# Gate and up products on the high half of a split input before the wait for its low half (gated cross-attention and MoE block, one core)

## The chip, the cores and the metric

The kernel runs on one core of a Trainium2 chip. Its time is the device time of one execution, in microseconds (us), as the median of the runs shown. The engines are TensorE (PE, with its weight loads PEld), VectorE (DVE), ScalarE (ACT), GpSimd (POOL) and SyncE (SP, which only issues transfers here).

## The reference, cut to what matters

```
x = x + tanh(g_xattn) * cross_attention(layernorm(x), ctx)        # 64 batches of 128 tokens, width 128
z = layernorm(x)                                                   # second norm
xf = layernorm(z) * ln_w + ln_b                                    # 8192 tokens x 128
logits = xf @ router_w                                             # 8 experts, top 1
shared = (silu(xf @ sh_gate) * (xf @ sh_up)) @ sh_down             # inner width 256
routed = for the token's expert e, with its score s:
         (silu(s*xf @ gate_w[e]) * (s*xf @ up_w[e])) @ down_w[e]
out = x + tanh(g_ffn) * (z + routed + shared)
```

## The kernel before

Every product with the gate and up weights is made of three matmuls that add up in one PSUM bank. Input and weights are split in a high part of reduced precision and a low part that holds the rest, and the bank gets high input x low weights, high input x high weights and low input x high weights. The input's high part `xf_hi` and its full value `xfT` are written by two activations of ScalarE, one after the other, from the bank that holds the transposed tokens (L496 and L497 in the first stage, L664 and L665 in the second). The low part `xf_lo` is their difference, a subtraction of VectorE that needs both (`xf_rest`, L819, in the first stage, `xf_rest2`, L1104, in the second).

**First stage.** The 64 batches go in 16 groups of four (a group is 512 tokens), two groups to a round of the loop over c. The order of the work on each engine is written out by hand, in one program for each engine, and the engines meet at semaphores alone. One round on TensorE holds the attention of two groups (context transposes L1174, scores L1185, values L1197, transposes of the probabilities L1205, attention L1213) and between them the feed-forward work of groups that are one or two rounds older: `z_transposes` (L1225), `shared_gate_up` (L1242), `logits` (L1252), `ranks` (L1259, L1262), `shared_down` (L1278). `shared_gate_up(g, m)` makes half m (128 of 256 columns) of gate and up for group g: three matmuls of 512 columns into the gate bank, which then signals `s_gate`, and three into the up bank, which then signals `s_gus`. ScalarE takes the gate bank through Silu (`shared_silu`, L504, after a table load L603 and before one at L620), VectorE multiplies the result with the up bank (`shared_hidden`, L828), and the half's banks are free for a later group when that is done (`s_hs`). In a round an odd group's half 0 comes right after the context transposes, and `z_transposes` of the next group stands behind it; an even group's half 0 comes ahead of the scores. The token rows are sorted by expert through DRAM (POOL's indirect transfers, L403).

**Second stage.** The 71 sorted tiles of 128 tokens go in 36 pairs n. In its loop TensorE does `z_transpose(c)` (L1356), `gate_and_up(c-1)` (L1379: three matmuls for each of the two tiles, gate and up together in one bank of 512 columns, here with the tokens as weights of the array), `hidden_transposes(c-2)` (L1394) and `down_products(c-3)` (L1406). ScalarE's Silu is L676, VectorE has L1104 (`xf_rest2`), L1113, L1122 and L1129, the last of which makes the results that POOL stores with two indirect transfers for each pair (L442). Ahead of the loop stand the last pieces of the first stage, mixed with `z_transpose(0)`, `z_transpose(1)` and `gate_and_up(0)`, and behind these `shared_down` of the last group, for which VectorE waits with `base` (L838).

Of the kernel before, what the change touches and what calls it, by code (L numbers as in the profile page):

```python
# [6 lines left out]
ACT = mybir.ActivationFunctionType  # L7
# [6 lines left out]
P = 128  # L14
# [11 lines left out]
def flamingo_kernel(nc, x, ctx_in, g_xattn, g_ffn, w_out, b_out, ln_w, ln_b, router_w,  # L26
# [3 lines left out]
    E, _, I = gate_w.shape  # L30
# [31 lines left out]
    with ExitStack() as stack:  # L62
        def sb(name, shape, dt=F32):
            return stack.enter_context(nc.sbuf_tensor(name, shape, dt))

        def sem(name):
            return stack.enter_context(nc.semaphore(name))
# [12 lines left out]
        lnw = sb("lnw", [P, 1])  # L80
        lnb = sb("lnb", [P, 1])
# [3 lines left out]
        gate_up_hi = sb("gate_up_hi", [P, E + 1, 2 * I], F32R)  # L85
        gate_up_lo = sb("gate_up_lo", [P, E + 1, 2 * I], F32R)
# [38 lines left out]
        xf_hi = sb("xf_hi", [P, 2, GROUP * P], F32R)  # L125
        xf_lo = sb("xf_lo", [P, 2, GROUP * P], F32R)
# [72 lines left out]
        s_zsq_a, s_zsq_b, s_zln, s_zroot0 = sem("s_zsq_a"), sem("s_zsq_b"), sem("s_zln"), sem("s_zroot0")  # L199
        s_zroot02, s_zerr, s_zroot, s_zb, s_bs = sem("s_zroot02"), sem("s_zerr"), sem("s_zroot"), sem("s_zb"), sem("s_bs")  # L200
        s_z, s_zT_ps, s_xfT, s_xf_lo, s_lg = sem("s_z"), sem("s_zT_ps"), sem("s_xfT"), sem("s_xf_lo"), sem("s_lg")
        s_gate, s_gus, s_as, s_hs, s_dn = sem("s_gate"), sem("s_gus"), sem("s_as"), sem("s_hs"), sem("s_dn")
        s_base0, s_base0_final, s_base = sem("s_base0"), sem("s_base0_final"), sem("s_base")
        s_lmax, s_hit, s_rev, s_best = sem("s_lmax"), sem("s_hit"), sem("s_rev"), sem("s_best")
# [11 lines left out]
        t_zT_ps, t_xfT, t_xf_lo = sem("t_zT_ps"), sem("t_xfT"), sem("t_xf_lo")  # L216
# [10 lines left out]
        def chunk_banks(g, m, attn):  # L227


            if m == 0:  # L230
                return banks[5], banks[6]
            at = 2 * ((attn + (g % 2 == 0 and attn < PAIRS)) % 2)
            return b_attn[at], b_attn[at + 1]
# [7 lines left out]
        def zd_bank(g):  # L241
            return banks[3] if g == GROUPS - 1 else b_zd[g % 2]
# [3 lines left out]
        b_zT2, b_hT, b_dn2 = banks[7], banks[0], banks[1]  # L246
# [13 lines left out]
        def tiles_of(n):  # L260
            return TILES_USED - 2 * n if n == TILE_PAIRS - 1 else 2
# [194 lines left out]
        def _(act):  # L456
# [32 lines left out]
            def copy_xf(g):  # L489
                h = g % 2  # L490
                act.wait_ge(s_zT_ps, g + 1)
                if g >= 2:
                    act.wait_ge(s_gus, CHUNKS * (g - 1))
                if g >= 4:
                    act.wait_ge(s_lg, 2 * (g // 2 - 1))
                act.activation(xf_hi[:, h, :], zd_bank(g)[:, :], ACT.Identity, bias=lnb[:, :], scale=lnw[:, :])  # L496
                act.activation(xfT[:, g % 4, :], zd_bank(g)[:, :], ACT.Identity, bias=lnb[:, :], scale=lnw[:, :]).then_inc(s_xfT, 1)  # L497

            def shared_silu(g, m, attn):
# [91 lines left out]
            for c in range(1, PAIRS + 1):  # L591
# [9 lines left out]
                if pair_live(routed):  # L601
                    copy_xf(2 * routed)
                    act.preload_act_table_set("silu_and_others")  # L603
# [29 lines left out]
                if pair_live(routed):  # L633
                    copy_xf(2 * routed + 1)
# [5 lines left out]
            final = PAIRS - 1  # L640
            z_norm(2 * final)
            copy_xf(2 * final)
            roots(PAIRS + 1)
            act.preload_act_table_set("silu_and_others")
# [10 lines left out]
            def affine(n):  # L655
                h = n % 2
                act.wait_ge(t_zT_ps, n + 1)
                if n >= 2:
                    act.wait_ge(t_gu, 2 * (n - 1))
                else:  # L660

                    act.wait_ge(s_gus, CHUNKS * (GROUPS - 1 + n))
                cols = slice(0, P * tiles_of(n))
                act.activation(xf_hi[:, h, cols], b_zT2[:, cols], ACT.Identity, bias=lnb[:, :], scale=lnw[:, :])  # L664
                act.activation(xfT[:, h, cols], b_zT2[:, cols], ACT.Identity, bias=lnb[:, :],  # L665
                               scale=lnw[:, :]).then_inc(t_xfT, 1)

# [10 lines left out]

            shared_silu(2 * final + 1, 0, PAIRS)
            affine(0)  # L680
            shared_silu(2 * final + 1, 1, PAIRS)
            for c in range(1, TILE_PAIRS + 1):
                if live2(c):
                    affine(c)
                if live2(c - 1):
                    routed_silu(c - 1)
# [471 lines left out]
        def _(pe):  # L1158
# [69 lines left out]
            def shared_gate_up(g, m, attn):  # L1228
                h, k = g % 2, CHUNKS * g + m
                if k == 0:  # L1230
                    pe.wait_ge(s_gu_lo, 1)
                pe.wait_ge(s_xf_lo, g + 1)
                if k >= 2:
                    pe.wait_ge(s_hs, k - 1)
                if m == 1 and attn < PAIRS:
                    pe.wait_ge(s_n1T if h == 1 else s_ctxT, 2 * attn + 2)
                if m == 1 and attn == PAIRS:
                    pe.wait_ge(s_val, GROUPS)
                gate_bank, up_bank = chunk_banks(g, m, attn)
                for bank, at, signal in ((gate_bank, m * P, s_gate), (up_bank, I + m * P, s_gus)):  # L1240
                    for i, (xf, w) in enumerate(((xf_hi, gate_up_lo), (xf_hi, gate_up_hi), (xf_lo, gate_up_hi))):
                        last = pe.matmul(bank[:, :], w[:, E, at:at + P], xf[:, h, :], start=(i == 0), stop=(i == 2))  # L1242
                    last.then_inc(signal, 1)

            def logits(g):
                p = g // 2
# [45 lines left out]
            for c in range(1, PAIRS + 1):  # L1292
# [14 lines left out]
                if pair_live(late):  # L1307
                    logits(2 * late + 1)
                    shared_gate_up(2 * routed, 0, attn)
# [53 lines left out]

            def gate_and_up(n, experts):
                h = n % 2
                pe.wait_ge(t_xf_lo, n + 1)
                for i in range(tiles_of(n)):
                    tile = slice(i * P, (i + 1) * P)
                    if n >= 2:
                        pe.wait_ge(t_hid, 2 * n + i - 3)  # L1370
                    elif n == 1:
                        pe.wait_ge(s_as, CHUNKS * (GROUPS - 1) + 1)
                        pe.wait_ge(s_hs, CHUNKS * (GROUPS - 1) + 1)
                    elif i == 0:
                        pe.wait_ge(s_base, GROUPS - 1)
                    else:
                        pe.wait_ge(s_free, PAIRS + 1)
                    for k, (xf, w) in enumerate(((xf_hi, gate_up_lo), (xf_lo, gate_up_hi), (xf_hi, gate_up_hi))):
                        last = pe.matmul(b_gur[h][i][:, :], xf[:, h, tile],  # L1379
                                         w[:, bass.ds(experts[i], 1), :].rearrange("p a n -> p (a n)"),  # L1380
                                         start=(k == 0), stop=(k == 2))
                    last.then_inc(t_gu, 1)
# [86 lines left out]
```

## Time and profile before

| | |
|---|---|
| median of 3 runs | 336.81 us (336.62 to 338.1) |
| the profiled execution | 332.75 us, its span 331.0 us |
| busy share of the span: PE, PEld, DVE, ACT, POOL | 86%, 76%, 73%, 69%, 58% |
| first stage | about 0 to 207 us of the span |
| second stage | about 207 to 331 us |

A time of a row is counted from the first instruction of the span. PE busy is the time in which a matmul is in flight, and matmuls overlap; the spacing of the weight loads (PEld) tells better how fast they follow each other. A row of the timeline has the start, the duration, the engine, the line, the operation, what it writes and reads, the shapes, how many instructions are merged in the row, and, in brackets, how long the engine had been idle before it and what released it.

### The profile page before, as it was taken

The page shows a single profiled execution, that of the slowest core. Times are in us where ns is not written, and L with a number is a line of the kernel's source. Part 1 is how long each engine was busy: PE and PEld are TensorE (multiplying, and loading weights), DVE is VectorE, ACT ScalarE, POOL GpSimd, SP SyncE. Part 2 cuts the span into 40 slices and gives each one's busy share as a digit, 9 for nine tenths or more (in the row PEclk, how much of TensorE's full clock was granted, in tenths as well). Part 3 has the DMA queues.
Part 4 walks back from the last instruction along what each step waited for, and adds up shares of the span by engine and source line. Part 5 has one row for each costly group of instructions (what it writes and reads, how often), then busy time and mean ns, then how long its engine had stood idle before and what let it go on. Part 6 is the DMA issues. An engine that isn't in the chain of part 4 may idle for free. (4 is left out here: it accounts for less than half of the span.)

```text
span 331.0 us, 7726 instructions
## 1 busy us (share of the span) xinstructions
PE 284.1 (86%) x1999; PEld 250.3 (76%) x1999; DVE 241.9 (73%) x873; ACT 227.8 (69%) x548; POOL 192.7 (58%) x288
## 2 busy tenths in 40 slices
PE   0787797989988989979889869899999999979970
PEld 0576587978978978869779758787788988868860
DVE  3519569689698798796767985889777877757850
ACT  3377798787986996987988777656566666646610
POOL 3242142286585683883883736747677775576773
PEclk9999999999999999999999999999999999999997
DMA  7997022044052063021020216754545444254310
GB/s 147 255 334 185 4 62 64 0 116 138 3 152 101 2 188 95 1 88 43 34 82 18 104 50 198 206 189 130 139 128 141 136 130 132 76 145 132 96 43 6
DMA packets 37449, 35.52 MB, mean 107 GB/s; under 512 B 4870, under 2 KB 33801, under 8 KB 37408
## 3 DMA queue, kind: packets, MB, share of 16 engines
q1 hardware_dynamic: 31776, 22.38, 26.3%
q0 software_dynamic: 5344, 12.66, 10.9%
q8 instruction: 18, 0.29, 0.4%
q14 instruction: 23, 0.19, 0.2%
q10 hardware_dynamic: 288, 0.00, 0.0%
HBM read 21.18 MB, written 14.30 MB: 107 GB/s over the span
## 5 line engine op out<-in xcount | busy, mean ns | idle before, releaser
L442 POOL DMA_INDIRECT out<-gate_up,srow x71 | 73.4, 1033 | 35.4 <-issue 32.1
L403 POOL DMA_INDIRECT sorted_rows<-rows,pos x64 | 63.5, 992 | 24.6 <-issue 18.0
L380 POOL TENSOR_SCALAR n<-x_sb,root,x_bias 128x128 f32<-128x128 f32 x60 | 26.3, 452 | 55.6 <-DVE x_bias L730 55.6
L664 ACT ACTIVATE xf_hi<-bank,lnb,lnw 128x256 fp32r<-128x256 f32 (+1 forms) x36 | 20.3, 563 | 41.6 <-PE bank L1356 41.5
L1406 PE MATMUL bank<-down,probsT 128*128 x284 | 38.2, 277 | 1.4 <-DVE gate_up L1129 1.4
L676 ACT ACTIVATE act_s<-bank,srow 128x256 f32<-128x256 f32 x71 | 33.6, 474 | 5.1 <-PE bank L1379 4.6
L1406 PEld LDWEIGHTS bank<-down,probsT 128*128 128x128 f32 x284 | 34.6, 192 | 2.8 <-issue 2.8
L1242 PE MATMUL bank<-xf_hi,gate_up_lo 128*128 128x512 f32 x64 | 28.0, 437 | 9.5 <-DVE hid_s L828 7.5
L1113 DVE SCALAR_TENSOR_TENSOR n1T<-bank,srow,act_s 128x256 f32<-128x256 f32 x71 | 33.8, 483 | 2.8 <-ACT act_s L676 2.4
L391 POOL TENSOR_SCALAR rows<-x,base_scale,base_bias 128x128 f32<-128x128 f32 x56 | 25.0, 458 | 16.9 <-DVE base_bias L812 16.7
L1379 PE MATMUL bank<-gate_up_lo,xf_hi 128*128 x71 | 31.2, 440 | 1.8 <-DVE xf_lo L1104 0.9
L1278 PE MATMUL bank<-down,hid_s 128*128 128x128 f32 x256 | 31.2, 275 | 0.0
L1278 PEld LDWEIGHTS bank<-down,hid_s 128*128 128x128 f32 x256 | 30.5, 192 | 0.8
L504 ACT ACTIVATE act_s<-bank 128x512 f32<-128x512 f32 x32 | 18.3, 595 | 18.5 <-PE bank L1242 18.4
L1104 DVE TENSOR_TENSOR xf_lo<-xfT,xf_hi 128x256 fp32r<-128x256 f32 (+1 forms) x36 | 15.1, 420 | 20.7 <-ACT xfT L665 20.6
L828 DVE TENSOR_TENSOR hid_s<-bank,act_s 128x512 f32<-128x512 f32 x32 | 21.5, 689 | 9.6 <-ACT act_s L504 6.6
L1379 PE MATMUL bank<-gate_up_hi,xf_lo 128*128 x71 | 28.1, 396 | 0.0
L1379 PE MATMUL bank<-gate_up_hi,xf_hi 128*128 x71 | 28.0, 394 | 0.0
L1242 PE MATMUL bank<-xf_lo,gate_up_hi 128*128 128x512 f32 x64 | 25.2, 394 | 0.0
L1242 PE MATMUL bank<-xf_hi,gate_up_hi 128*128 128x512 f32 x64 | 25.2, 394 | 0.0
L1122 DVE COPY probsT<-bank 128x512 f32<-128x512 f32 (+1 forms) x36 | 24.3, 674 | 0.3 <-PE bank L1394 0.3
L753 DVE SCALAR_TENSOR_TENSOR x<-bank,row_inv,x_sb 128x128 f32<-128x128 f32 x64 | 18.0, 344 | 6.2 <-PE bank L1213 6.1
(145 smaller groups left out, 697.5 us busy)
## 6 DMA issues: line engine op xcount, KB each, us to landing
srow<-sorted_rows SPq DMA_DIRECT2D x71, 129.0 KB, 2.1
x_sb<-in_x SPq DMA_DIRECT2D x16, 256.0 KB, 3.7
ctx_sb<-in_ctx SPq DMA_DIRECT2D x16, 240.0 KB, 4.4
sorted_rows<-filling SPq DMA_DIRECT2D x9, 129.0 KB
out<-gate_up,srow POOLq DMA_INDIRECT x71, 2.4
gate_up<-in_L_ffn_gate_w SPq DMA_DIRECT2D x1, 1024.0 KB, 7.6
gate_up<-in_L_ffn_up_w SPq DMA_DIRECT2D x1, 1024.0 KB, 10.1
sorted_rows<-rows,pos POOLq DMA_INDIRECT x64, 2.9
```

What stands on the lines that cost most here:

```text
L380: last = pool.tensor_scalar(n1[:, h, j, :], x_sb[:, g % X_RING, j, :], root[:, q % 2, t:t + 1], x_bias[:, q % 2, t:t + 1], ALU.mult, ALU.add)
L391: last = pool.tensor_scalar(rows[:, at + j, BASE:BASE + H], x1[:, slot, j, :], base_scale[:, slot, j:j + 1], base_bias[:, slot, j:j + 1], ...
L403: pool.indirect_dma_start(out=scratch, out_offset=bass.IndirectOffsetOnAxis(ap=pos[:, p % 2, t:t + 1], axis=0), in_=rows[:, GROUP * slot + ...
L442: pool.indirect_dma_start(out=out_rows, out_offset=bass.IndirectOffsetOnAxis(ap=srow_i[:, slot, i, TOKEN:TOKEN + 1], axis=0), in_=res[:, n ...
L676: act.activation(act_r[:, i], b_gur[h][i][:, 0:I], ACT.Silu, scale=srow[:, slot, i, SCORE:SCORE + 1]).then_inc(t_act, 1)
L828: dve.tensor_tensor(hid_s[:, g % 2, m, :], chunk_banks(g, m, attn)[1][:, :], act_s[:, m, :], ALU.mult).then_inc(s_hs, 1)
L1113: dve.scalar_tensor_tensor(hid_r[:, h, i], b_gur[h][i][:, I:2 * I], srow[:, slot, i, SCORE:SCORE + 1], act_r[:, i], ALU.mult, ALU.mult).th ...
L1122: dve.tensor_copy(hidT_r[:, h, 0:tiles, :], b_hT[:, 0:tiles * I].rearrange("p (i m) -> p i m", i=tiles)).then_inc(t_hT, 1)
L1242: last = pe.matmul(bank[:, :], w[:, E, at:at + P], xf[:, h, :], start=(i == 0), stop=(i == 2))
L1278: last = pe.matmul(zd_bank(g)[:, j * H:(j + 1) * H], hid_s[:, h, m, j * P:(j + 1) * P], down[:, E, m, :], start=(m == 0), stop=(m == CHUNK ...
L1379: last = pe.matmul(b_gur[h][i][:, :], xf[:, h, tile], w[:, bass.ds(experts[i], 1), :].rearrange("p a n -> p (a n)"), start=(k == 0), stop= ...
L1406: last = pe.matmul(b_dn2[:, i * H:(i + 1) * H], hidT_r[:, h, i, m * P:(m + 1) * P], down[:, bass.ds(experts[i], 1), m, :].rearrange("p a n ...
```

## The change

Both producers of `xf_hi` signal a semaphore of their own, `s_xf_hi` in the first stage and `t_xf_hi` in the second. Products wait for that one first. In the first stage half 0 of a group runs its two high-input matmuls for gate, then the two for up, then waits for `s_xf_lo`, then runs the low-input matmul for gate and the one for up. Half 1 keeps its order. In the second stage the order within a tile becomes high x low, high x high, low x high, and the wait for `t_xf_lo` stands ahead of the third matmul of a pair's first tile.

```diff
-                act.activation(xf_hi[:, h, :], zd_bank(g)[:, :], ACT.Identity, bias=lnb[:, :], scale=lnw[:, :])
+                act.activation(xf_hi[:, h, :], zd_bank(g)[:, :], ACT.Identity, bias=lnb[:, :], scale=lnw[:, :]).then_inc(s_xf_hi, 1)
...
-                act.activation(xf_hi[:, h, cols], b_zT2[:, cols], ACT.Identity, bias=lnb[:, :], scale=lnw[:, :])
+                act.activation(xf_hi[:, h, cols], b_zT2[:, cols], ACT.Identity, bias=lnb[:, :],
+                               scale=lnw[:, :]).then_inc(t_xf_hi, 1)
...
-                pe.wait_ge(s_xf_lo, g + 1)
+                pe.wait_ge(s_xf_hi, g + 1)
...
-                for bank, at, signal in ((gate_bank, m * P, s_gate), (up_bank, I + m * P, s_gus)):
-                    for i, (xf, w) in enumerate(((xf_hi, gate_up_lo), (xf_hi, gate_up_hi), (xf_lo, gate_up_hi))):
-                        last = pe.matmul(bank[:, :], w[:, E, at:at + P], xf[:, h, :], start=(i == 0), stop=(i == 2))
-                    last.then_inc(signal, 1)
+                if m == 0:
+
+                    for bank, at in ((gate_bank, 0), (up_bank, I)):
+                        pe.matmul(bank[:, :], gate_up_lo[:, E, at:at + P], xf_hi[:, h, :], start=True, stop=False)
+                        pe.matmul(bank[:, :], gate_up_hi[:, E, at:at + P], xf_hi[:, h, :], start=False, stop=False)
+                    pe.wait_ge(s_xf_lo, g + 1)
+                    for bank, at, signal in ((gate_bank, 0, s_gate), (up_bank, I, s_gus)):
+                        pe.matmul(bank[:, :], gate_up_hi[:, E, at:at + P], xf_lo[:, h, :], start=False, stop=True).then_inc(signal, 1)
+                else:
+                    for bank, at, signal in ((gate_bank, P, s_gate), (up_bank, I + P, s_gus)):
+                        pe.matmul(bank[:, :], gate_up_lo[:, E, at:at + P], xf_hi[:, h, :], start=True, stop=False)
+                        pe.matmul(bank[:, :], gate_up_hi[:, E, at:at + P], xf_hi[:, h, :], start=False, stop=False)
+                        pe.matmul(bank[:, :], gate_up_hi[:, E, at:at + P], xf_lo[:, h, :], start=False, stop=True).then_inc(signal, 1)
...
-                pe.wait_ge(t_xf_lo, n + 1)
+                pe.wait_ge(t_xf_hi, n + 1)
...
-                    for k, (xf, w) in enumerate(((xf_hi, gate_up_lo), (xf_lo, gate_up_hi), (xf_hi, gate_up_hi))):
+                    for k, (xf, w) in enumerate(((xf_hi, gate_up_lo), (xf_hi, gate_up_hi), (xf_lo, gate_up_hi))):
+                        if i == 0 and k == 2:
+                            pe.wait_ge(t_xf_lo, n + 1)
```

## Rows read from the trace of the kernel before

**Rows 1.** Windows: busy us (instructions) by engine, granted clock, DMA share, GB/s
```profile
80.00:100.00 20.00, 18.62 (x150) 16.97 (x150) 16.32 (x72) 17.24 (x46) 12.58 (x24) 1.00 0.29 89
260.00:280.00 20.00, 20.00 (x137) 17.84 (x137) 15.18 (x34) 12.36 (x28) 14.48 (x14) 1.00 0.46 131
```

**Rows 2.** Waits, whole span: who waited for whom, us, times, longest
```profile
PEld bank L1242 <- DVE xf_lo L819: 2.8, 7, 1.0
...
PE bank L1242 <- DVE xf_lo L819: 1.5, 1, 1.5
...
PE bank L1379 <- DVE xf_lo L1104: 0.9, 1, 0.9
```

**Rows 3.** Timeline around the products of group 0
```profile
31.09 1.86 PEld L1185 LDWEIGHTS bank<-ctxT,n1T 128*128 128x128 f32 x16
...
31.33 0.77 ACT L496 ACTIVATE xf_hi<-bank,lnb,lnw 128x512 fp32r<-128x512 f32 x1
...
33.78 0.68 DVE L819 TENSOR_TENSOR xf_lo<-xfT,xf_hi 128x512 fp32r<-128x512 f32 x1
34.58 0.19 PEld L1242 LDWEIGHTS bank<-xf_hi,gate_up_lo 128*128 128x128 f32 x1 [1.63 <-issue]
...
34.69 0.19 PEld L1242 LDWEIGHTS bank<-xf_hi,gate_up_hi 128*128 128x128 f32 x1
...
34.93 0.19 PEld L1242 LDWEIGHTS bank<-xf_lo,gate_up_hi 128*128 128x128 f32 x1
...
35.85 0.19 PEld L1242 LDWEIGHTS bank<-xf_hi,gate_up_lo 128*128 128x128 f32 x1
...
36.98 0.60 ACT L504 ACTIVATE act_s<-bank 128x512 f32<-128x512 f32 x1 [0.80 <-PE bank L1242]
```

**Rows 4.** Timeline around the products of an odd group, 7
```profile
117.25 0.19 PEld L1242 LDWEIGHTS bank<-xf_hi,gate_up_lo 128*128 128x128 f32 x1 [0.31 <-DVE xf_lo L819]
...
119.85 0.42 PEld L1225 LDWEIGHTS bank<-ident,rows 128*128 128x128 f32 x4 [1.37 <-ACT rows L558]
...
123.31 1.08 ACT L504 ACTIVATE act_s<-bank 128x512 f32<-128x512 f32 x2
```

**Rows 5.** Timeline around the products of an even group, 6
```profile
100.28 0.69 DVE L819 TENSOR_TENSOR xf_lo<-xfT,xf_hi 128x512 fp32r<-128x512 f32 x1
100.89 1.28 DVE L828 TENSOR_TENSOR hid_s<-bank,act_s 128x512 f32<-128x512 f32 x2
...
101.72 0.47 PE L1242 MATMUL bank<-xf_hi,gate_up_lo 128*128 128x512 f32 x1 [0.89 <-DVE hid_s L828]
...
102.69 0.60 ACT L504 ACTIVATE act_s<-bank 128x512 f32<-128x512 f32 x1 [1.02 <-PE bank L1242]
...
103.45 0.69 DVE L828 TENSOR_TENSOR hid_s<-bank,act_s 128x512 f32<-128x512 f32 x1
...
105.17 0.66 DVE L738 TENSOR_REDUCE neg_max<-bank 128x4 f32<-128x480 f32 x1 [0.23 <-PE bank L1185]
...
106.19 0.60 ACT L504 ACTIVATE act_s<-bank 128x512 f32<-128x512 f32 x1 [1.76 <-PE bank L1242]
```

**Rows 6.** Timeline where the second stage begins
```profile
207.36 0.41 DVE L1104 TENSOR_TENSOR xf_lo<-xfT,xf_hi 128x256 fp32r<-128x256 f32 x1
...
208.01 0.19 PEld L1379 LDWEIGHTS bank<-gate_up_lo,xf_hi 128*128 128x128 f32 x1 [1.11 <-issue]
...
209.28 1.98 PEld L1278 LDWEIGHTS bank<-down,hid_s 128*128 128x128 f32 x16
...
211.49 0.69 DVE L838 TENSOR_TENSOR rows<-bank,rows 128x512 f32<-128x512 f32 x1 [1.14 <-PE bank L1278]
```

**Rows 7.** Timeline of one pair in the middle of the second stage
```profile
250.48 0.43 DVE L1104 TENSOR_TENSOR xf_lo<-xfT,xf_hi 128x256 fp32r<-128x256 f32 x1 [0.69 <-ACT xfT L665]
...
252.09 0.19 PEld L1379 LDWEIGHTS bank<-gate_up_lo,xf_hi 128*128 128x128 f32 x1
```

**Rows 8.** Timeline, the store at which POOL has caught up
```profile
233.29 0.98 POOL L442 DMA_INDIRECT out<-gate_up,srow  x1 [1.25 <-DVE gate_up L1129]
```

More of the change, by code:

```diff
@@ L201, in flamingo_kernel @@
         s_z, s_zT_ps, s_xfT, s_xf_lo, s_lg = sem("s_z"), sem("s_zT_ps"), sem("s_xfT"), sem("s_xf_lo"), sem("s_lg")
+        s_xf_hi, t_xf_hi = sem("s_xf_hi"), sem("t_xf_hi")
         s_gate, s_gus, s_as, s_hs, s_dn = sem("s_gate"), sem("s_gus"), sem("s_as"), sem("s_hs"), sem("s_dn")
```

## The prediction

> **What bounds the kernel now.** I read the windows first. No engine is full in the first stage, where TensorE has a matmul in flight for 18.62 of 20 us and ScalarE works 17.24; in the second TensorE is busy in all of its 20 us and the others are not [rows 1]. So the first stage goes by a ring of waits between the engines, and the second by TensorE's own stream of instructions. The clock is 1.00 in both windows, so no part of this is about the clock [rows 1]. The chain that ended last says nothing here: it has only the last two stores.
>
> Then the list of waits, to see how much stands behind `xf_lo` at all. The reader is to see how little that is: 2.8 us in seven times, which include a longest of 1.0, then 1.5 and 0.9 in one time each [rows 2]. So 5.2 us is all that can be taken away at the place where it stands. The timeline then tells which of it sets the end, group by group. Four places are different.
>
> Group 0. Its high part is ready at 31.33 + 0.77 = 32.10 and TensorE is free at 31.09 + 1.86 = 32.95, but the low part comes at 34.46, because VectorE's program has the statistics of the next groups ahead of it. TensorE stands still until 34.58, 1.63 us [rows 3].
>
> Odd groups (six of them like the one shown: 1, 3, 5, 7, 9, 11). TensorE waits 0.31 us for the low part. Six times that and the one of 1.0 make the 2.8 us [rows 2, 4].
>
> Even groups. VectorE makes the low part by 100.97, but TensorE starts at 101.72, just after the first of two `hid_s` products of VectorE (L828, merged as 1.28 us from 100.89), which frees the banks [rows 5]. The row of waits counts a wait of 1.0 here for the low part; the matmul's own row names the right one. As VectorE's order has the low part ahead of that product, the low part never comes last there.
>
> Second stage. In the steady part the low part of a pair is made at 250.48 + 0.43 = 250.91 and the products begin at 252.09, 1.18 us later, and so on for pairs 9 to 26 and from 29 on [rows 7]. Only pair 0 has a wait, 1.11 us of idle weight loading ahead of 208.01, for a low part that is ready at 207.77 [rows 6].
>
> **The change part by part.** The signals added to the two activations, 16 and 36, cost nothing that I can place: both activations exist already, and the one after them on ScalarE starts 0.6 us later in any case.
>
> Group 0. Weight loads inside a block follow each other by 0.23 us (the seventh is at 35.85, which is 34.69 + 5 x 0.23), and the second comes 0.11 after the first [rows 3]. Four high products now run from 32.95 on, done with by 34, in the hole. The low part releases the fifth load at the time at which it now releases the first, 34.58; the sixth is at 34.69, and half 1 begins at 34.92 in place of 35.85: 4 x 0.23 = 0.93 us earlier. Does that reach the end? ScalarE waits for half 1's gate bank and stands idle for 0.80 us until 36.98; then come the table load, the roots and the softmax of the round, without a pause [rows 3]. Half 0's Silu comes 2 x 0.23 = 0.46 us earlier too, its end at about 35.7 is before half 1's gate at about 36.05, so it isn't late next. VectorE has its product of half 0 at about 35.7 and not 36.35, so the maxima for the softmax come 0.6 us earlier, and they had over 1 us to spare. So 0.93 us at this place, and all of the round behind it moves, because ScalarE sets it. I found no wait on a transfer between here and 207 us that could hold it back. Below, it could be 0.6 us if VectorE's chain is what decides; above, 1.6, the whole hole.
>
> Odd groups. The block begins 0.31 us earlier and its low products are no longer late, but behind it stands `z_transposes`, which waits 1.37 us for ScalarE's L558, and the gate bank is read only at 123.31, five us later, after a table load [rows 4]. ScalarE's work there needs nothing of this block. So 6 x 0.31 = 1.9 us goes into a longer wait at L1225: nothing.
>
> Even groups. Nothing starts earlier, and here is the cost. The gate bank's last product now stands behind two of the up bank's, so `s_gate` comes 2 x 0.23 = 0.46 us later, and ScalarE is waiting for it: its Silu is at 102.69 after 1.02 us of idling [rows 5]. It will be at 103.15. What is queued behind it on ScalarE is a tanh and two weight copies, and then the Silu of half 1, which now waits 1.76 us for its own gate bank at 106.19. That wait takes the 0.46. On VectorE the product at 103.45 comes 0.35 later, the next maximum moves by about 0.15, and the second one at 105.17 has 0.23 us of idling ahead of it for TensorE, which takes the rest [rows 5]. TensorE itself has the scores to do. So nothing, with covers of 1.76 and about 0.1 us; without ScalarE's cover it would be 0.46 for each of the six even groups 2 to 12, 2.8 us. For the last groups, 13 to 15, the same delay ends ahead of a ScalarE that is busy or that waits for later transposes.
>
> Pair 0. The wait at 208.01 is for a low part of 207.36 + 0.41 [rows 6]. TensorE is free for it about 1.1 us before 208.01, which is room for two high products and the few register instructions that find the expert. The third load then goes at 207.8 to 208.0 in place of 208.01 + 0.11 + 0.23 = 208.35, and the last product group, then `shared_down` at 209.28, comes 0.47 to 0.7 us earlier. I take 0.6. VectorE idles 1.14 us for just this `shared_down` until 211.49 [rows 6], with the first pairs' products queued behind it, so 0.6 passes on, and from there TensorE's stream sets the pace. POOL is the engine that could eat it: it stores a backlog from 221 us on. But at 233.29 it idles 1.25 us for a result [rows 8], some 0.9 more than its usual pause, so it has caught up and follows.
>
> Other pairs. No wait to take away. The wait added to the third load is for a low part that is 1.18 us old. TensorE's loads keep their number, as the weights are loaded for each product before and after: nothing. What if a wait in the middle of a block, though long fulfilled, keeps the next weight load from being drawn ahead? The row for a load that isn't drawn ahead is the 0.11 between the first and the second of a block [rows 3]. For 36 pairs that is 4.0 us, in a stage in which TensorE is full. Against it: a block's first load, which has a wait too, follows the load before it with no more than the usual spacing wherever the wait is fulfilled. I take nothing.
>
> The Trainium skill bears on this point, in "TensorE: Matmul & The Clock Gate", section "Part 2: What happens when you issue a matmul": weight loads can be pulled ahead of matmuls in flight, and one takes its columns divided by 1.2, in ns, so an estimate by that page is 107 ns for each load that is not. By that, 36 x 0.107 = 3.9 us would be lost; no row of before has such a wait in the middle of a block, so this case's trace neither confirms nor excludes it.
>
> Sum: 0.93 + 0.6 = 1.5 us less. The profiled execution's own time is 332.75 (span 331.0 and 1.75 around it), which would become 331.2. The median of the runs, 336.81, lies 4.1 above that execution, and what lies between I can't read from a profile, so I take the same 1.5 off it: **335.3 us**.
>
> **The rivals.** (a) Only one of the two gains arrives, the other being swallowed (VectorE's chain in round 2, POOL's or a transfer's wait in the second stage): 0.6 to 0.93 less, 336.0. For it: many engines meet at each place. Against: the idle times named above. (b) Nothing arrives, since both holes refill: 336.8. (c) Slower, by the later gate signal. Place: the Silu of the even groups' half 0. Price: 6 x 0.46 = 2.8, less 1.5, is 1.3 slower: 338.1. It decides from the point at which the 1.76 us on ScalarE, or the cover of 0.1 on VectorE's maxima, is used up; the latter is thin, but behind it there is only ScalarE's softmax, later than the table load. (d) The wait in the middle of a block exposes a load: 4.0 less 1.5, 339.3. (e) All of the 5.2 us counts: 331.6.
>
> That last one has a rule beside it. The Trainium skill, "Perfetto Trace Analysis", section "Identifying the Most-Contended Engine", says to take the busiest engine and go for its gaps; TensorE is that by the page of the profile (86%, weight loads 76%). The row against it is the 1.37 us at L1225, behind the odd blocks [rows 4].
>
> **How the numbers follow.** My forecast 0.58, with its own range of 334.8 to 335.8; (a) 0.15; (b) 0.10; (c) 0.08; (d) 0.04; (e) or a part of the odd groups' waits 0.05. A measurement of this kernel tells about 0.5%, 1.7 us, from no change, and my 1.5 lies close under it, so the forecast is split: 0.25 of its 0.58 beyond it, 0.33 within. With (e), and a little of the spread of the runs (0.4% between lowest and highest), faster is 0.34; slower has (c) by half and (d), 0.08; the rest is same, 0.58. The range leaves out (d), the outer side of (c) and (e): 334.2 to 337.6.
>
> **What the changed profile would show.** Right: four loads at about 33 to 34 us, the fifth at 34.6, the table load at 36.7 in place of 37.59; rounds of the same length as before (23 us from one odd block to the next); L1225's wait behind odd blocks up from 1.37 to about 1.7; the Silu of half 0 in even groups 0.46 later, of half 1 with 1.3 us of idling in place of 1.76; pair 0's `shared_down` 1.5 us earlier against the start of the span, and pairs of the same 2.95 us as 252.09 is from the next. Wrong: a round longer than before, pairs longer than before (d), or a first gain that is gone by group 1.

## The result: slower, and the clock fell

| | before | after |
|---|---|---|
| median, both on one chip, 18 runs each | 336.51 us (332.64 to 338.71) | 339.42 us (337.75 to 342.91) |
| profiled execution, its span | 332.75, 331.0 us | 338.14, 336.4 us |
| mean granted clock of the profiled execution | 0.993 | 0.960 |

The ratio is 1.0131, with a 95% interval of 1.01 to 1.0162: slower by 1.3%. The prediction was 335.3 us, with a range of 334.2 to 337.6, and 0.08 for slower. The measured time is outside it.

The first view is the clock. These are the core's line of the changed kernel, and the granted clock in its profile page, in tenths (9 is 90% or more), for 40 slices of 8.4 us:

```profile
core 0: 336.4 us, clock 0.960
```

```profile
PEclk9999999999987999979979798999999999999996
```

The profile page of before has a 9 in each slice from the first to the last but one. Here six slices in the middle have 7 or 8. A mean of 0.960 with only the levels 1.00 and 0.50 means that 2 x (1 - 0.960) x 336.4 = 26.9 us went by at half clock, 1.2 GHz in place of 2.4; in before it was 2 x 0.007 x 331.0 = 4.6 us. All of before's, and 6.4 us of the changed kernel's, lie in the pause at the end, where only the last stores are left and half clock costs nothing; the other 20.5 us lie in the middle. I call a drop to half clock a fall. All 18 executions of the changed kernel had a clock of 0.949 to 0.962.

The second view places the falls. Busy time and number of instructions (x) by windows of the changed kernel (us, PE, PEld, DVE, ACT, POOL, granted clock, DMA share, GB/s): first two whole rounds, from one odd block to the next, then the stretches at half clock.

```profile
69.90:92.90 23.00, 20.59 (x163) 18.88 (x162) 18.99 (x82) 19.33 (x51) 15.20 (x26) 1.00 0.31 90
92.90:118.20 25.30, 23.66 (x164) 21.45 (x162) 19.02 (x82) 19.36 (x51) 15.22 (x27) 0.87 0.28 83
...
97.90:104.73 6.83, 6.83 (x24) 5.79 (x24) 4.33 (x21) 3.52 (x7) 4.82 (x7) 0.50 0.46 139
145.69:149.10 3.41, 3.41 (x12) 2.72 (x12) 3.26 (x19) 3.06 (x5) 2.94 (x6) 0.50 0.15 56
169.58:172.99 3.41, 3.41 (x14) 2.83 (x12) 1.68 (x3) 3.18 (x5) 2.94 (x5) 0.50 0.08 28
190.06:193.47 3.41, 3.41 (x11) 2.72 (x12) 3.22 (x19) 1.35 (x4) 2.73 (x3) 0.50 0.35 119
207.13:210.54 3.41, 3.41 (x17) 3.32 (x16) 0.51 (x3) 0.81 (x3) 1.98 (x3) 0.50 0.75 224
```

The two rounds hold the same work (162 weight loads, 82 and 51 instructions on VectorE and ScalarE); the one with a fall in it is 2.3 us longer. The next question is what TensorE did ahead of a fall. The same odd group, 5, in the timelines of weight loads of both kernels (start, length, instruction, idle time before it and its releaser), before first:

```profile
94.11 0.19 PEld L1242 LDWEIGHTS bank<-xf_hi,gate_up_lo 128*128 128x128 f32 x1 [0.31 <-DVE xf_lo L819]
...
95.15 0.19 PEld L1242 LDWEIGHTS bank<-xf_lo,gate_up_hi 128*128 128x128 f32 x1
96.67 0.42 PEld L1225 LDWEIGHTS bank<-ident,rows 128*128 128x128 f32 x4 [1.33 <-ACT rows L558]
97.05 0.97 PEld L1252 LDWEIGHTS bank<-router,xfT 128*128 128x128 f32 x8
97.94 0.19 PEld L1242 LDWEIGHTS bank<-xf_hi,gate_up_lo 128*128 128x128 f32 x1
```

and after:

```profile
92.94 0.19 PEld L1245 LDWEIGHTS bank<-xf_hi,gate_up_lo 128*128 128x128 f32 x1
...
93.52 0.19 PEld L1246 LDWEIGHTS bank<-xf_hi,gate_up_hi 128*128 128x128 f32 x1
93.75 0.42 PEld L1249 LDWEIGHTS bank<-xf_lo,gate_up_hi 128*128 128x128 f32 x2
95.85 0.42 PEld L1227 LDWEIGHTS bank<-ident,rows 128*128 128x128 f32 x4 [1.68 <-ACT rows L559]
96.24 0.97 PEld L1263 LDWEIGHTS bank<-router,xfT 128*128 128x128 f32 x8
97.13 0.19 PEld L1252 LDWEIGHTS bank<-xf_hi,gate_up_lo 128*128 128x128 f32 x1
...
101.77 0.33 PEld L1246 LDWEIGHTS bank<-xf_hi,gate_up_hi 128*128 128x128 f32 x1
102.20 0.33 PEld L1245 LDWEIGHTS bank<-xf_hi,gate_up_lo 128*128 128x128 f32 x1
```

The idle 0.31 us ahead of the block is gone, and the wait behind it has become 1.68 in place of 1.33. Between the last load of the block and the first of half 1 TensorE has only that idle time, four transposes and eight matmuls of 8 columns (`logits`). I call this the thin stretch. It was 97.94 - 95.15 = 2.8 us and is now 97.13 - (93.75 + 0.23) = 3.15. The fall of this round begins at 97.90, 0.8 us after its end. Those at 145.69 and 169.58 begin just after the thin stretches of groups 9 and 11, whose half 1 starts at 145.51 and 169.20. The two at 190.06 and 207.13 lie where the stages meet: the first right behind sixteen matmuls of 8 columns in a row (L1263, with 0.74 us of idle time ahead of them), the second behind sixteen more (with 0.75 us) and the block that follows; between the two, TensorE stands idle for 3.1 us ahead of group 14's half 0, at 198.45. Neither is behind an odd group's thin stretch. While the clock is at half, loads of 512-column products follow each other by 0.43 us and not 0.23.

The third view is a ledger: when `shared_down` begins (L1278 before, L1289 after), in us from the start of the span, read from the trace of each kernel.

| | before | after | difference |
|---|---|---|---|
| groups 0, 1, 3 | 41.20, 60.29, 83.31 | 40.41, 59.48, 82.50 | -0.8 |
| group 5 (fall at 97.9) | 106.46 | 107.79 | +1.3 |
| group 7 | 129.51 | 130.81 | +1.3 |
| group 9 (145.7) | 152.57 | 154.57 | +2.0 |
| group 11 (169.6) | 175.59 | 178.27 | +2.7 |
| group 13 (190.1) | 195.46 | 199.71 | +4.25 |
| group 15 (207.1) | 209.28 | 214.56 | +5.3 |
| the span | 331.0 | 336.4 | +5.4 |

Until the first fall the change is ahead, as was predicted. Each later step of the ledger is a fall; without one (group 7, and the whole stage after 214) nothing is lost or gained.

One word on the numbers: a ratio compares only the executions of each kernel that lie within 1.5% of its fastest, a median takes all of them, so the table below gives both.

### The profile page after: what moved, and what is told of

It reads as the page before. It is cut to its first block and busy times, and to the rows that moved or that the text cites. A ratio compares the mean times of both kernels' runs of the same rounds, so it can differ in the third digit from the quotient of the medians.

```text
span 336.4 us, 7726 instructions
## 1 busy us (share of the span) xinstructions
PE 291.9 (87%) x1999; PEld 257.7 (77%) x1999; DVE 241.5 (72%) x873; ACT 228.1 (68%) x548; POOL 193.5 (58%) x288
## 5 line engine op out<-in xcount | busy, mean ns | idle before, releaser
L1289 PEld LDWEIGHTS bank<-down,hid_s 128*128 128x128 f32 x256 | 32.1, 200 | 0.9
L1289 PE MATMUL bank<-down,hid_s 128*128 128x128 f32 x256 | 32.6, 283 | 0.0
L505 ACT ACTIVATE act_s<-bank 128x512 f32<-128x512 f32 x32 | 18.3, 595 | 20.5 <-PE bank L1249 11.9
L1407 PEld LDWEIGHTS bank<-ident,n1T 128*128 128x128 f32 x142 | 17.5, 140 | 5.8 <-issue 0.6
L514 ACT ACTIVATE probs<-bank,neg_max 128x120 f32<-128x120 f32 x64 | 21.9, 367 | 0.0
L1407 PE MATMUL bank<-ident,n1T 128*128 128x128 f32 x142 | 21.5, 273 | 0.4 <-DVE probsT L1124 0.4
```

Of the source, the lines that this page charges most:

```text
L514: last = act.activation(probs[:, h, j, 0:K], b_attn[g % 4][:, j * K:(j + 1) * K], ACT.Exp, bias=neg_max[:, h, j:j + 1], accum_out=probs[:, ...
L1289: last = pe.matmul(zd_bank(g)[:, j * H:(j + 1) * H], hid_s[:, h, m, j * P:(j + 1) * P], down[:, E, m, :], start=(m == 0), stop=(m == CHUNK ...
L1407: last = pe.transpose(b_hT[:, at:at + P], hid_r[:, h, i, m * P:(m + 1) * P], ident[:, :])
```

## The experiments

Two theories stood after the result. **Clock:** the change makes the clock fall more often, by the longer thin stretch behind the odd groups' half 0. **Order:** the clock is a symptom, and the cost is in the change's own instructions (the later gate signal of the even groups, or the wait in the middle of a block). x1 to x4 ran on one chip, x5 to x8 on another, x9 to x11 on a third. An unused product is a matmul of 512 columns on weights whose result nothing reads.

| kernel | median us (lowest to highest, runs) | mean clock (range) | before on that chip, median | ratio, 95% interval |
|---|---|---|---|---|
| x1, before again | 337.12 (332.49 to 338.52, 12) | 0.978 (0.969 to 0.992) | 336.38 | 0.9968, 0.9926 to 1.001 |
| x2, odd groups alone | 341.17 (340.6 to 342.06, 6) | 0.960 (0.949 to 0.967) | 336.38 | 1.0129, 1.0088 to 1.0171 |
| x3, all but odd groups | 336.18 (333.7 to 340.66, 12) | 0.978 (0.968 to 0.983) | 336.38 | 0.9986, 0.9951 to 1.0021 |
| x4, change, 5 unused products | 336.93 (334.45 to 340.26, 12) | 0.978 (0.966 to 0.987) | 336.38 | 1.0029, 0.999 to 1.0068 |
| x5, change, all gaps filled | 333.57 (332.38 to 337.21, 12) | 0.988 (0.973 to 0.993) | 337.84 | 0.9978, 0.9925 to 1.003 |
| x6, before, all gaps filled | 336.17 (334.34 to 338.46, 12) | 0.987 (0.980 to 0.991) | 337.84 | 1.0002, 0.9956 to 1.0047 |
| x7, as x5, gate first | 334.23 (332.89 to 335.28, 12) | 0.987 (0.982 to 0.993) | 337.84 | 0.996, 0.9923 to 0.9998 |
| x8, change, 2 unused products | 337.51 (333.19 to 342.68, 12) | 0.976 (0.966 to 0.988) | 337.84 | 0.9993, 0.9942 to 1.0045 |
| x9, odd order, old wait | 337.83 (332.44 to 340.63, 12) | 0.981 (0.969 to 0.992) | 337.87 | 0.9939, 0.988 to 0.9997 |
| x10, before with less work | 342.96 (340.89 to 344.34, 6) | 0.947 (0.938 to 0.951) | 337.87 | 1.0207, 1.0137 to 1.0278 |
| x11, all but odd groups, filled | 335.32 (332.6 to 338.5, 12) | 0.985 (0.979 to 0.992) | 337.87 | 0.995, 0.9897 to 1.0003 |

**x1, before again.** No edit.

> The kernel before, unchanged, for the granted clock of each of its executions. Theory T (the clock): the profile of before at clock 0.993 was one of its best executions, and others have falls of the clock too, fewer than the changed kernel's 0.96: clocks of 0.97 to 0.99 and a median near 336.5 us. Rival U (the falls are due to the change alone): every execution stands near 0.993.

The kernel before has a clock of 0.969 to 0.992 over its executions, not the 0.993 of the execution whose profile the prediction was read from. The falls in x1's profile are fewer than the change's, two of 3.4 us at 194 and 204.5 us, where the stages meet, and none is behind an odd group. Over all executions of all kernels, each kernel with a level of its own, the time rises by 2.6 us for 0.01 less clock. The ratio of this unchanged kernel is 0.9968, so a ratio within 0.3% of 1 says nothing here.

Not all of the scatter is the clock. x1's profiled span is 4.5 us longer than before's. Of these, 0.8 to 0.9 are there by group 0, ahead of any fall, and stay to group 11; the two falls bring 2.9 by group 15; and 0.8 come in the second stage at full clock.

**x2, the odd groups alone, and x3, everything but the odd groups.** Other groups, and in x2 the second stage, stay as before; x3 has `g % 2 == 0` and the second stage changed. The cut is against the changed kernel.

```diff
-                pe.wait_ge(s_xf_hi, g + 1)
+                early = g % 2 == 1
+                pe.wait_ge(s_xf_hi if early else s_xf_lo, g + 1)
...
-                if m == 0:
+                if m == 0 and early:
...
```

> Only the half 0 blocks of odd groups start on the high part; all else as before. Theory T: this is the part that does the harm, since it moves 0.3 us of idling from ahead of the block to behind it, next to the wait of z_transposes, so that the stretch between two dense blocks grows from 2.6 to 3.0 us and the clock falls in it: clock near 0.96, and 3 to 5 us slower than before, 340. Rival S (the shift): the falls come from the shift of all later work by the gain at group 0; then this kernel is like before. Rival G (the later gate signal of even groups): like before.

> The whole change but for odd groups, whose half 0 keeps the old wait and order. Theory T: the two gains (group 0 and pair 0, together 1.5 us) without the harm: clock as before, 335.0 us. Rival S: clock near 0.96 and 339. Rival G: 338 or more.

x2 alone gives the loss and the clock of the whole change, x3 neither. x2's median is 4.8 us above before's, where the whole change's is 2.9 above: x2 lacks the two gains. x3 missed its 335.0: its time is that of before, and it doesn't show the 1.5 us. Weight loads of x2 around the same group, 5:

```profile
95.90 0.42 PEld L1250 LDWEIGHTS bank<-xf_lo,gate_up_hi 128*128 128x128 f32 x2
97.98 0.42 PEld L1227 LDWEIGHTS bank<-ident,rows 128*128 128x128 f32 x4 [1.66 <-ACT rows L559]
98.37 0.97 PEld L1264 LDWEIGHTS bank<-router,xfT 128*128 128x128 f32 x8
99.26 0.19 PEld L1254 LDWEIGHTS bank<-xf_hi,gate_up_lo 128*128 128x128 f32 x1
```

A thin stretch of 99.26 - 96.13 = 3.15 us, as in the change. The clock in 40 slices, x2 first and x3 behind it:

```profile
PEclk9999999999989979969999977999999999999996
```

```profile
PEclk9999999999999999999999959999999999999997
```

x2's clock falls in the rounds; x3's only near 195 us, where x1's does too. So the even groups' late gate signal and the second stage's wait don't bring the loss: both are in x3, which isn't slower. What is bad is in the odd groups, where no engine waits longer for what TensorE makes. Of Order, only their own order is left, which x9 tests.

**x9, the odd groups' new order with the old wait.** The same sequence of matmuls as x2's, but the block still begins when the low part is there. The rest is as before. The cut is against the changed kernel.

```diff
-                pe.wait_ge(s_xf_hi, g + 1)
+                early = g % 2 == 1
+                pe.wait_ge(s_xf_lo, g + 1)
...
-                if m == 0:
+                if m == 0 and early:
...
```

> Only half 0 of odd groups has the new order of its six products (gate signal late), but it still waits for the low part first, so it doesn't begin early. Theory T (the stretch of little work behind an early block lets the clock fall): as before, clock 0.975 to 0.982, 336 to 337.5 us. Rival (the order of the products or the later gate signal of odd groups does it): as with odd groups changed in full, clock 0.96, 341 us.

```profile
94.47 0.19 PEld L1246 LDWEIGHTS bank<-xf_hi,gate_up_lo 128*128 128x128 f32 x1 [0.30 <-DVE xf_lo L821]
...
95.28 0.42 PEld L1250 LDWEIGHTS bank<-xf_lo,gate_up_hi 128*128 128x128 f32 x2
97.04 0.42 PEld L1227 LDWEIGHTS bank<-ident,rows 128*128 128x128 f32 x4 [1.33 <-ACT rows L559]
...
98.32 0.19 PEld L1254 LDWEIGHTS bank<-xf_hi,gate_up_lo 128*128 128x128 f32 x1
```

The weight loads of x9, again at group 5: the 0.30 us are ahead of the block, the thin stretch is 98.32 - 95.51 = 2.8, and the clock is 0.981, that of before. The order of the products does nothing to the clock; that the block starts 0.31 us earlier is what brings the falls. The two ran on different chips, but before's mean clock was 0.978 to 0.979 on each. As x2 and x9 hold the same matmuls, this also says that it isn't the amount of TensorE's work that counts here, but where the idle time lies.

**x10, the kernel before with less to do.** The odd groups' half 0 leaves out its two products with the low part of the input (8 groups, 16 matmuls of 512 columns), so its result lacks that part. Nothing of the change is in it.

```diff
+                    parts = ((xf_hi, gate_up_lo), (xf_hi, gate_up_hi), (xf_lo, gate_up_hi))
+                    if m == 0 and h == 1:
+                        parts = parts[:2]
...
```

> The kernel before, but half 0 of odd groups leaves out the low input's product for gate and for up, two matmuls of 512 columns in each of eight groups: 0.46 us less work each, all other waits as they were. The stretch between the dense blocks grows by 0.46 us, without any of the change. Theory T: less work and yet slower: clock 0.955 to 0.965, 339 to 341 us. Rival (it is the early start itself, or the new semaphore, and not the length of the stretch): no slower than before, 336 us or a little less.

```profile
95.59 0.19 PEld L1245 LDWEIGHTS bank<-xf_hi,gate_up_lo 128*128 128x128 f32 x1 [0.31 <-DVE xf_lo L819]
...
96.16 0.19 PEld L1245 LDWEIGHTS bank<-xf_hi,gate_up_hi 128*128 128x128 f32 x1
98.15 0.42 PEld L1225 LDWEIGHTS bank<-ident,rows 128*128 128x128 f32 x4 [1.79 <-ACT rows L558]
...
99.43 0.33 PEld L1245 LDWEIGHTS bank<-xf_hi,gate_up_lo 128*128 128x128 f32 x1
```

Weight loads of x10 at group 5. The block starts as late as before and is two products shorter, so the thin stretch is 99.43 - 96.16 = 3.3 us. The windows of x10 from the same place, and one round later (columns as above):

```profile
99.43:102.84 3.41, 3.41 (x12) 2.73 (x12) 3.26 (x18) 3.24 (x5) 2.94 (x6) 0.50 0.72 209
123.32:126.73 3.41, 3.41 (x12) 2.74 (x11) 3.32 (x19) 3.04 (x4) 2.94 (x6) 0.50 0.72 212
```

Half clock from the first load after the stretch, and the same again behind groups 9 and 11 (147.2 and 171.1 us); three more falls lie where the stages meet, and one in the second stage, at 239. Sixteen matmuls fewer make the kernel 2.1% slower, and 0.947 is the lowest clock of all. Both are beyond what was expected. This is the strongest evidence for Clock, as none of the change's waits and orders is in this kernel.

**x4 and x8, the change with unused products in the thin stretch.** In `z_transposes`, ahead of its wait for `s_z`; x8 has `range(2)`.

```diff
+                if g % 2 == 0 and 2 <= g < GROUPS - 2:
+                    pe.wait_ge(s_base, g - 1)
+                    for _ in range(5):
+                        pe.matmul(zd_bank(g)[:, :], gate_up_hi[:, E, 0:P], gate_up_hi[:, E, :], start=True, stop=True)
```

> The changed kernel with five matmuls of 512 columns on constant weights, into the bank that z_transposes will overwrite, ahead of its wait in rounds with an even group 2 to 12; they compute nothing that is used. They fill the 1.4 us in which TensorE idles. Theory T: the falls of the clock at the odd blocks are gone, clock 0.98 to 0.99, 332 to 333.5 us, which would be 1% faster than before. Rival (the clock has nothing to do with that stretch): clock 0.96 and 339 or more.

> The changed kernel with two unused matmuls behind odd blocks in place of five: a dose. They fill 0.46 us, somewhat more than the 0.31 that the change moved there. Theory T: already most of the falls are gone, clock near that of before, 0.975 to 0.98, 336 to 337 us. Rival (filling helps by adding work at large, not by closing this stretch): near the changed kernel, clock 0.96, 338.5.

Adding work takes the loss away: 0.978 and 0.976 against the change's 0.955, and a time like that of before. In both profiles the falls behind odd groups are gone, and what is left lies between 187 and 198 us. Two products do about what five do, as was expected of x8; x4 was expected at 332 to 333.5 us and missed it. Neither shows the predicted gain in its time.

**x5, x6, x7 and x11, every sparse place filled.** Five products as in x4 (four in x6 and x11), three ahead of the logits of groups 12 and 13 and nine ahead of half 0 of group 14, where the stages meet; the last two fill the place between 187 and 208 us. x5 is the change, x6 the kernel before, x7 the change with each bank finished before the next (high, high, wait, low), x11 the change without its odd groups.

```diff
+            def spare(bank, n):
+                for _ in range(n):
+                    pe.matmul(bank[:, :], gate_up_hi[:, E, 0:P], gate_up_hi[:, E, :], start=True, stop=True)
+            pe.wait_ge(s_hs, CHUNKS * (2 * final - 1) - 1)
+            spare(banks[5], 3)
...
+            pe.wait_ge(s_xfT, 2 * final + 1)
+            spare(zd_bank(2 * final), 9)
```

> The changed kernel with unused matmuls in three places: five behind odd blocks as in the run before, three ahead of the logits of the second last pair of groups, and nine in the 2.4 us in which TensorE waits for the banks of group 14. Theory T (the clock): the falls at 190 to 210 us go as well, clock 0.99, 332 to 333 us, 1% faster than before. Rival (the falls at 190 to 210 have another cause than idle or sparse stretches): clock stays at 0.98, 336.5 us.

> The kernel before with the same unused matmuls (four in place of five behind odd blocks). Theory T: clock 0.99, 333 to 334.5 us. Against the changed kernel with the same filler this shows what the change is worth with the clock out of it: by the sum of the prediction 1.5 us; by the rival that the later gate signal costs 0.46 us for each even group, the changed one would be 1.3 us slower than this one.

> The filled changed kernel, but half 0 completes gate (two high products, the wait, the low one) before it starts up, so that the gate signal is not late. Theory T: within 0.6 us of the filled changed kernel, since the later Silu of even groups was covered and group 0 loses two of its four early products. Rival (the late gate costs): 1.5 to 2.8 us faster than the filled changed kernel.

> The change without odd groups, with the filler of the filled kernel before (four, three, nine). Theory T: both gains and the clock held, like the filled changed kernel, 333.5 to 334.5 us at a clock of 0.988; 1.5 us under the filled kernel before. Rival (the odd groups' early start is worth something once the clock is held): 1 us or more slower than the filled changed kernel.

The core's line of x5, its clock in 40 slices, and its weight loads behind the block of group 5:

```profile
core 0: 330.7 us, clock 0.989
```

```profile
PEclk9999999999999999999999999999999999999995
```

```profile
94.00 0.42 PEld L1253 LDWEIGHTS bank<-xf_lo,gate_up_hi 128*128 128x128 f32 x2
94.47 1.11 PEld L1224 LDWEIGHTS bank<-gate_up_hi 128*128 128x128 f32 x5
96.11 0.42 PEld L1231 LDWEIGHTS bank<-ident,rows 128*128 128x128 f32 x4 [0.53 <-ACT rows L559]
96.50 0.97 PEld L1267 LDWEIGHTS bank<-router,xfT 128*128 128x128 f32 x8
97.39 0.19 PEld L1256 LDWEIGHTS bank<-xf_hi,gate_up_lo 128*128 128x128 f32 x1
```

The stretch is as long as the change's (3.15 us), but five products stand in it, 0.53 us of idle time are left, and the clock stays at 1.00 up to the pause at the end. That is this execution, the fastest of the twelve; the profiles of x6 and x11 still have one fall each, at 202 us. x5 and x6 have nearly the same filling (42 unused products and 36) and the same clock, so their difference is in the main the change itself: means of 334.40 and 336.17, 1.8 us less, of which 0.001 of clock is 0.3. That leaves 1.5, with an uncertainty that I work out from the scatter of the two sets of 12, with the clock taken out, as about 1.1 either way. Their two ratios lie closer, by 0.0024 or 0.8 us, with intervals that overlap, so taken alone the times make the gain likely and don't fix its size. x7 is at 334.25 in the mean, so the later gate signal costs nothing that can be told (0.15 us). x11, on another chip, has 335.39; that is no surer than the difference of the chips. The medians of x5, x6 and x11 lie 0.6 to 1.7 us above what was expected of them.

I don't claim a faster version. x5's median is 1.3% under that of before on its chip, and its ratio, 0.9978, has 1 in its interval; x7's interval, 0.9923 to 0.9998, ends just short of 1.

## Why the prediction was wrong

**The sum was right as far as it went.** *Group 0.* Timeline of the changed kernel, answering to [rows 3]:

```profile
31.28 1.86 PEld L1187 LDWEIGHTS bank<-ctxT,n1T 128*128 128x128 f32 x16
...
33.06 0.19 PEld L1245 LDWEIGHTS bank<-xf_hi,gate_up_lo 128*128 128x128 f32 x1
33.17 0.19 PEld L1246 LDWEIGHTS bank<-xf_hi,gate_up_hi 128*128 128x128 f32 x1
33.41 0.19 PEld L1245 LDWEIGHTS bank<-xf_hi,gate_up_lo 128*128 128x128 f32 x1
33.64 0.19 PEld L1246 LDWEIGHTS bank<-xf_hi,gate_up_hi 128*128 128x128 f32 x1
34.73 0.30 PEld L1249 LDWEIGHTS bank<-xf_lo,gate_up_hi 128*128 128x128 f32 x2 [0.90 <-DVE xf_lo L821]
35.07 0.19 PEld L1252 LDWEIGHTS bank<-xf_hi,gate_up_lo 128*128 128x128 f32 x1
...
36.81 1.28 ACT L621 ACT_TABLE_LOAD   x1
```

Four loads run in the hole, and the fifth comes with the low part. Half 1 is at 35.07 in place of 35.85, 0.78 earlier, the table load at 36.81 in place of 37.59, and the ledger carries 0.8 to group 3. But this execution had reached the scores 0.19 us later (31.28 in place of 31.09), before the change could act. Counted from the scores, half 1 begins after 3.79 us in place of 4.76: 0.97 less, where 0.93 was predicted.

*Pair 0.* Before's last block of the first stage begins here, 4.04 us ahead of `shared_down` at 209.28 [rows 6]:

```profile
205.24 0.19 PEld L1242 LDWEIGHTS bank<-xf_hi,gate_up_lo 128*128 128x128 f32 x1
```

In the changed kernel:

```profile
211.11 0.19 PEld L1252 LDWEIGHTS bank<-xf_hi,gate_up_lo 128*128 128x128 f32 x1
...
213.02 0.19 PEld L1392 LDWEIGHTS bank<-gate_up_hi,xf_hi 128*128 128x128 f32 x1
213.70 0.19 PEld L1392 LDWEIGHTS bank<-gate_up_hi,xf_lo 128*128 128x128 f32 x1 [0.49 <-DVE xf_lo L1106]
...
214.56 1.98 PEld L1289 LDWEIGHTS bank<-down,hid_s 128*128 128x128 f32 x16
```

That is 3.45 us, 0.59 less; 0.6 was predicted. From here on the offset between the two kernels stays (5.3, then 5.4 at the end), so it isn't given back.

Both gains are in the traces of the kernels with the change, whatever their times. The two distances, in us (x7, with only two early products in group 0, has 4.24 and 3.45):

| | scores to half 1, group 0 | last block to `shared_down` |
|---|---|---|
| before, x1, x6 | 4.76, 4.76, 4.77 | 4.04, 4.04, 4.03 |
| after, x3, x4, x5, x8 | 3.79, 3.78, 3.78, 3.79, 3.78 | 3.45, 3.46, 3.45, 3.46, 3.46 |

What hides these 1.5 us in a time like x3's or x4's is scatter ahead of and behind them. The scores of group 0 are reached at 30.8 us in one execution (x3) and 32.3 in another (x4), with the same instructions ahead of them. And from the last `shared_down` to the last weight load it is 112.1 us in before and 112.2 in after, 112.9 in x1, and 113.1 to 114.5 in x3 to x8, all at full clock; TensorE's waits for the sorted rows from DRAM (`srow`) differ too: 1.5 us in before, 2.6 in after, 3.0 in x1, 3.7 in x4 and 4.5 in x7.

*Even groups.* ScalarE of the changed kernel, Silu of half 0 and of half 1 of group 4, answering to [rows 5]:

```profile
79.20 0.60 ACT L505 ACTIVATE act_s<-bank 128x512 f32<-128x512 f32 x1 [1.36 <-PE bank L1249]
...
82.23 0.60 ACT L505 ACTIVATE act_s<-bank 128x512 f32<-128x512 f32 x1 [1.30 <-PE bank L1254]
```

The idle time ahead of half 0's is 1.36 and not 1.02, that of half 1's 1.30 and not 1.76: the late gate goes into ScalarE's cover, as predicted, and the round 69.93 to 92.94 is 23.0 us as before. Rival (c) falls, by this and by x7.

*The wait in the middle of a block.* Rival (d) falls as well. In group 5 above the low products' first load is 0.23 us behind the one ahead of it, across a fulfilled wait. In the second stage the same (249.04 behind 248.81), and pairs follow each other by 2.95 us (251.72, 254.67). The measured time lies close to the 339.3 of (d), by chance: not one of its 4.0 us is there.

**The step that failed** is the one on the odd groups: "So 6 x 0.31 = 1.9 us goes into a longer wait at L1225: nothing." The first half is right: the wait is 1.68 in place of 1.33 (1.37 in [rows 4]). The "nothing" is wrong, and with it the sentence "The clock is 1.00 in both windows, so no part of this is about the clock". Idle time was moved from ahead of a dense block (a run of 512-column matmuls without a pause) to behind it, next to idle time and little matmuls that were there already. No engine waits for those 0.31 us, so in a sum of waits they are free; for the clock they aren't: the mean clock went to 0.955, from the 0.978 of before. Falls are worth 0.7 us (3.4 us at half clock, groups 9 and 11) to 2.1 (6.8 us, group 5) in the first stage, and 1.6 at each of the two later ones. In the profiled execution they make +5.4 + 0.8 + 0.6 = 6.8 us, against the predicted gain: 3.5 behind the odd groups 5, 9 and 11, and some 3.2 where the stages meet. The latter aren't the odd groups' doing as far as is shown, as x1 and x3 have falls there too. By the medians the loss is 2.9 + 1.5 = 4.4, since before has falls of its own there, and x2, which has the loss without the gains, is 4.8 above before.

**The second fault was the basis.** That "what lies between I can't read from a profile" was said of the 4.1 us between the profiled execution and the median. In the main it is the clock: 0.993 against a mean of 0.978 is 0.015, and at 2.6 us for 0.01 that is an estimate of 3.9. This leaves nothing for the rest of the scatter, which x1 shows to be there (some 1.6 of its 4.5 us), so 3.9 is on the high side. The profiled execution had few waits for `srow` beside having no fall. No view of the one profile shows that this kernel has falls in other executions, as its clock is 1.00 up to the pause at its end; but an execution that is 1.2% faster than the median of its kernel is a reason to look for a cost that it happens to lack.

The Trainium skill has a remark that bears on the point, in "TensorE: Matmul & The Clock Gate", section "A second HAM failure mode: psum-queue depth-cycling": in a kernel that cycles through PSUM banks, TensorE idles briefly between groups of matmuls so often that the clock swings between its two levels. This case agrees as to brief idle times, though here they are waits for ScalarE's rows: 1.68 us of it behind each odd block, where 1.33 brought fewer falls. The Trainium skill's section "Part 2: What happens when you issue a matmul" on the same page says that weight loads are pulled ahead of matmuls in flight; from it the prediction weighed 3.9 us for loads that aren't. This case agrees with the pulling ahead: the loads go on 0.23 us apart over a wait that is fulfilled.

**Shown, and open.** Shown: the loss sits in the odd groups (x2, x3), comes by the earlier start and not by the order (x9), comes as well without the change if the block ends earlier (x10), and goes when the gap is filled (x4, x8, x5). Open: which of the idle time and the little matmuls in the thin stretch counts how much; why the same stretch is followed by a fall in some rounds (97.9 us) and not in others (74 us) of one execution; whether unused products elsewhere would hold the clock as well, which no run tried; what sets the waits for `srow`, and why x3 and x4, at the clock of before and with both gains in their traces, have before's time in the mean (336.02 and 336.88 against 336.34) and not 1.5 us less. So the gain is shown at its two places in the traces, and only x5 and x7 against x6 make it likely in the whole time.

## What to carry to other kernels

Where TensorE works in dense blocks with thin stretches between them, a change that takes nothing from the critical path can still lengthen such a stretch and drop the clock. Ask of each moved matmul what the stretch behind it looks like, and not only who waits for it. Compare the granted clock over many executions, not over one profile each, before any line of the two is compared. If a change in the order loses to the clock, a few unused products in the gap are a cheap test, and here they gave the loss back.

## What the runs showed of the hardware

- 0.35 us more of a thin stretch in six places (2.8 to 3.15 us, idle time in it 1.33 to 1.68) took the mean clock from 0.978 (before) to 0.955 (after) and 0.960 (x2).
- At half clock 512-column products followed each other by 0.43 us, at full clock by 0.23 (after, group 6 against group 5).
- Leaving out 16 matmuls of some 2000 made the kernel before 2.1% slower (x10). Adding 30 to the changed kernel took its median from 339.4 to 336.9 (x4), and adding 42 to 333.6 (x5, on another chip).
- One fall of 3.4 us costs 0.7 us in the first stage (groups 9 and 11) and 1.6 where the stages meet. Over the executions 0.01 of mean clock goes with 2.6 us of 337, which includes whatever else differs between them.
- With the same instructions and at full clock, the second stage took from 112.1 us (before) to 112.9 (x1); over all the kernels it took up to 114.5 (x7), with waits for rows from DRAM of 1.5 to 4.5 us.
